# Copying turned rows out of PSUM on ScalarE, and the edge product one chunk later

### Which function is being tuned?

```python
def _L0_gnn_ref(x, adj_a, adj_b, W_sa, a_sa, W_gcnb, b_gcnb, Wa, ba, Wb, bb):
    attn_a = sigmoid(concatenate([adj_a @ x, x], axis=1) @ Wa.T + ba)
    attn_b = sigmoid(concatenate([adj_b @ x, x], axis=1) @ Wb.T + bb)
    h = x @ W_sa
    scores = (h @ a_sa[0, :Hd])[:, None] + (h @ a_sa[0, Hd:])[None, :]
    e = where(adj_a != 0, exp(-leaky_relu(scores, 0.01)), 0.0)
    x_a = (e / (sum(e, axis=1, keepdims=True) + 1e-05)) @ h
    x_b = adj_b @ (x @ W_gcnb) + b_gcnb
    return sigmoid(attn_a * x_a + attn_b * x_b)

def _L1_gnn_ref(x, adj, weight, bias, node_w, edge_w):
    node_att = softmax(x @ node_w, axis=0)
    h = x @ edge_w
    edge_att = softmax(where(adj > 0, h @ h.T, NEG_BIG), axis=1)
    return adj * (node_att * edge_att) @ (x @ weight) + bias

h = maximum(_layernorm(x), 0.0)                  # x is 3327 x 256, adj 3327 x 3327
x = x + _L0_gnn_ref(h, adj, adj, ...)
h = maximum(_layernorm(x), 0.0)
x = x + _L1_gnn_ref(h, adj, ...)
```

### Which lines change?

ScalarE instead of VectorE does all 26 copies of turned tiles out of PSUM. In the loop they stand in the same iterations as before (every fifth, from iteration 17), behind the exponentials of that iteration. The last pair is copied at score 10 in ScalarE's order; on VectorE it stood at score 6. The edge product stands in TensorE's chunk 19 instead of 18; what it waits for and what it computes stay the same.

```diff
 # ScalarE
+            def turn_copy(n):
+                act.wait_ge(turn_mm, n + 1)
+                nc.scalar.activation(ht[:, :, n * P:(n + 1) * P], tr16[n % 2][:, 0:4 * P].rearrange("p (q i) -> p q i", q=2 * KC),
+                                     ACT.Copy).then_inc(turn_out, 1)
...
                 if 2 <= k - 7 < S_GROUPS:
                     spread(k - 7)
+                if k % CPS == 2 and s >= 1:
+                    for i in tiles:
+                        turn_copy(i - UT)
...
             for i in strip_tiles(s):
                 gate_tanh(i)
                 mix_tanh(i)
+            for u in range(UT):
+                turn_copy(UT * (s - 1) + u)
...
+                if n == TURN_AT:
+                    for u in range(UT):
+                        turn_copy(T - UT + u)
 # VectorE
-            def turn_copy(n):
-
-                vec.wait_ge(turn_mm, n + 1)
-                v.tensor_copy(ht[:, :, n * P:(n + 1) * P], tr16[n % 2][:, 0:4 * P].rearrange("p (q i) -> p q i", q=2 * KC)).then_inc(turn_out, 1)
...
-                if k % CPS == 2 and s >= 1:
-                    for i in tiles:
-                        turn_copy(i - UT)
...
-            for u in range(UT):
-                turn_copy(UT * (s - 1) + u)
...
-                if n == NORM_AT - 1:
-                    for u in range(UT):
-                        turn_copy(T - UT + u)
 # TensorE
-                if k == Q_CHUNK - 6:
+                if k == Q_CHUNK - 5:
 
                     pe.wait_ge(turn_out, OT)
```

### What did one profiled run look like?

How to read it: one execution, slowest core, us unless ns; L and a number is a source line. 1 busy time by engine, 2 the same in 40 slices (tenths; PEclk the granted TensorE clock), 3 DMA queues, 4 the chain that set the end, 5 groups by cost and what they waited for, 6 DMA issues and landing times.

```text
span 487.0 us, 10599 instructions; the slowest of 8 cores (482.8 to 487.0 us)
## 1 busy us (share of the span) xinstructions
PE 445.1 (91%) x4059; PEld 369.6 (76%) x4059; DVE 444.8 (91%) x1124; ACT 336.8 (69%) x635; POOL 80.1 (16%) x118
## 2 busy tenths in 40 slices
PE   8798999969999959999999989898989999984787
PEld 8653667858888838888887878787878788883565
DVE  1899879998999986999999999999999998889984
ACT  1243669886989756897979797979797934547580
POOL 0144400102021100101010101010101000449200
PEclk9898999988999989999999999999999999998899
DMA  7829100633555542636364636464645113800001
GB/s 183 265 40 132 38 3 0 85 58 56 79 106 87 99 61 46 107 61 125 61 125 61 125 61 126 61 119 65 112 74 105 23 44 88 216 23 1 1 0 36
DMA packets 31442, 38.47 MB, mean 79 GB/s; under 512 B 1920, under 2 KB 22304, under 8 KB 31392
## 3 DMA queue, kind: packets, MB, share of 16 engines
q0 software_dynamic: 9360, 22.16, 30.2%
q1 hardware_dynamic: 21264, 14.69, 10.6%
q10 hardware_dynamic: 768, 0.95, 0.8%
HBM read 56.11 MB, written 3.83 MB: 123 GB/s over the span
## 4 chain that ended last, share of the span: by engine, by line
DVE 72%; PE 13%; issue 6%; ACT 5%; DMA 3%; SPq 0%; DVEq 0%; ACTq 0%
DVE work L822 21%; DVE work L704 18%; PE acc L226 4%; PE acc L1317 4%; DMA work<-in_x 3%; DVE mix L847 2%; DVE work L959 2%; DVE work L981 2%; DVE mix L861 2%; DVE mix L855 2%; DVE xin L882 2%; DVE stats L885 2%; DVE hparts L698 2%; DVE ht L693 2%; DVE stats L661 2%
## 5 line engine op out<-in xcount | busy, mean ns | idle before, releaser
L1191 PE MATMUL acc<-yv,work 128*128 128x258 f16 x1352 | 172.6, 275 | 10.9 <-DVE mix L861 10.8
L1203 PE MATMUL acc<-yv,work 128*128 128x257 f16 x1352 | 170.5, 274 | 1.5 <-DVE work L704 1.4
L822 DVE SCALAR_TENSOR_TENSOR work<-work,kgcol 128x256 f32<-128x256 f32 x338 | 156.4, 473 | 0.0
L1191 PEld LDWEIGHTS acc<-yv,work 128*128 128x128 f16 x1352 | 131.1, 98 | 32.9 <-DVE mix L861 13.4
L440 ACT ACTIVATE work<-work,bcol 128x256 f32<-128x256 f32 x338 | 142.2, 500 | 9.3 <-DVE work L704 8.8
L1203 PEld LDWEIGHTS acc<-yv,work 128*128 128x128 f16 x1352 | 131.5, 97 | 20.8 <-DVE work L704 2.3
L704 DVE TENSOR_TENSOR work<-work 128x1280 f16<-128x1280 f32 (+1 forms) x65 | 99.6, 1532 | 2.7 <-ACT work L448 2.7
L448 ACT ACTIVATE work<-work 128x1280 f16<-128x1280 f32 (+1 forms) x65 | 85.0, 1308 | 17.6 <-DVE work L822 16.7
L318 POOL DMA_DIRECT2D work<-in_strips x65 | 34.9, 538 | 280.4 <-DVE work L822 141.2
L226 PE MATMUL acc<-whi,ht 128*128 128x512 f16 (+3 forms) x224 | 41.9, 278 | 4.6 <-DVE ht L687 3.0
L1317 PE MATMUL acc<-work 128*128 128x257 f16 (+1 forms) x208 | 26.8, 284 | 10.5 <-DVE work L981 9.3
(11 more groups left out here) (159 smaller groups left out, 534.3 us busy)
## 6 DMA issues: line engine op xcount, KB each, us to landing
work<-in_strips POOLq DMA_DIRECT2D x52, 320.0 KB, 4.5
work<-in_strips POOLq DMA_DIRECT2D x13, 384.0 KB, 4.6
xin<-in_x SPq DMA_DIRECT2D x13, 256.0 KB, 4.8
work<-h_rows SPq DMA_DIRECT2D x2, 1536.0 KB, 13.1
h_rows<-hparts SPq DMA_DIRECT2D x13, 128.0 KB, 1.8
work<-in_x SPq DMA_DIRECT2D x2, 768.0 KB, 16.5
work<-in_x SPq DMA_DIRECT2D x1, 1280.0 KB, 18.0
h_rows<-whi SPq DMA_DIRECT2D x7, 128.0 KB, 2.2
```

Source lines behind the costliest of these rows:

```text
L822: v.scalar_tensor_tensor(out=w, in0=w, scalar=kgcol[:, j:j + 1], in1=a_ring[:, k % AR, j - a, :], op0=ALU.min, op1=ALU.mult).then_inc(mask ...
L1191: nc.tensor.matmul(bank_a(i)[:, 0:D + 2], a_ring[:, k % AR, j - a, c], yv[:, j, (Y_HI, Y_LO)[q], :], start=(j == 0 and q == 0), stop=(j == ...
L1203: mm = nc.tensor.matmul(bank_w(i)[:, 0:D + 1], x_ring[:, k % XR, q, j - a, c], yv[:, j, (V_HI, V_CROSS)[q], 0:D + 1], start=(j == 0 and q ...
```

### How fast was the old version?

| what | value |
| --- | --- |
| median of 3 runs | 488.22 us |
| the profiled execution's own time | 488.68 us |
| span of its slowest core (core 5) | 487.0 us; the eight cores 482.8 to 487.0 us |
| busy, TensorE matmul | 445.1 us (91%) |
| busy, VectorE | 444.8 us (91%) |
| busy, ScalarE | 336.8 us (69%) |
| chain that ended last, by engine | VectorE 72%, TensorE 13%, issue 6%, ScalarE 5% |
| ScalarE, eviction of 128x512 f32 from PSUM to fp16 (line 396), mean of one | 598 ns |

### What was predicted before the run?

VectorE was taken to set the pace between about 150 and 390 us, TensorE close behind. The sum was 488.2 - 5.5 (stall) - 5 (copies) + 0.7 (end), near 478.4 us; predicted 478.5 us, range 475 to 484.5 us.

### Faster or slower?

Faster: a run takes 2.4% less time than it did.

The changed kernel takes 476.49 us (474.17 to 476.82, four runs), against 487.93 us (487.46 to 488.31, four runs) before: a ratio of 0.9756 with a 95% interval of 0.9723 to 0.9788. It is faster, by some 11.4 us. Executions in which the cores of one die ran longer at a lower clock (one of 487.52 us with the copies alone, one of 513.5 us with the edge product alone) are left out of every comparison.

The account below looks back on a forecast made before the run.

Parts of the forecast that it names:

- the two waits were one stall: At the edge product, TensorE's 5.6 us wait and VectorE's 5.5 us wait are one stall, which vanishes, saving 5.5 us.
- both parts of the change were needed for the stall: At the edge product, moving one chunk on gives TensorE about 4.4 us of other work; copies also come earlier.
- VectorE's copies are worth about 5 us: In the strip loop, copies off VectorE save about 5 us, as TensorE can give back only 8.0 us of waiting.
- bound of 7.4 us: Between 150 and 390 us, VectorE's two copies per strip took 7.4 us, saved there if nothing else binds.
- ScalarE's copies cost nothing in the loop: In the loop, ScalarE pays about 1.1 us per pair but its next work has slack, so nothing is charged.
- The way to end slower: ScalarE's late work delays VectorE 0.9 us in 11 strips and the stall moves: about 492 us; slower had chance 0.04.
- the scores at the end would cost up to 1 us more: Where scores are evicted at the end, ScalarE's copies cost up to 1 us, entered as 0.7 us.

### Why was the prediction right, and where a term was off?

The forecast was 478.5 us in a range of 475 to 484.5 us, with faster as the likely side; 476.49 us was measured, against 487.93 us before.

**The main cause.** Two gains make up the result. One stall at the edge product is gone: moving that product one chunk on, with the copies left on VectorE, brought the kernel from 488.1 to 481.9 us. And VectorE, which sets the pace of the loop over the strips, does two copies fewer per strip: with the copies on ScalarE too, a strip takes 24.17 instead of 24.83 us and the kernel 476.5 us.

**That the two waits were one stall** (TensorE's 5.6 us for VectorE's copy and VectorE's 5.5 us for TensorE) was right. When the first went, the second went with it, and a kernel with only the edge product moved was shorter by 6.3 us over the strips around it. The term was put at 5.5 us, so 0.8 us too low on the trace. In the kernel before, TensorE's granted clock read 0.50 after it had stood for 5.58 us, and the edge product took 4.34 us; it took 2.27 us where no such wait stood ahead of it. Together with the ten matmuls behind it the low clock held TensorE 2.8 us longer, while VectorE waited for it; how much of the kernel's time that is was not tried by itself. The prediction took the edge product's 552 ns per matmul as it stood, and did not ask why it was so slow for its columns: 339 ns is what it takes at a granted clock of 1.00. VectorE's 5.5 us were not the whole loss either, since it stood 0.54 us once more, for a split that ScalarE made late.

**That both parts of the change were needed for the stall** was implied: the chunk's 4.4 us of other work first, the earlier copies for the rest. The two are nearly substitutes. With the copies on ScalarE alone and the edge product in its old place, TensorE waited 1.37 us, its clock stayed at 1.00, and the kernel took 476.9 us, within 0.4 us of the whole change and closer than the runs tell apart. The move, which alone is worth 6.2 us, adds by the traces 0.37 us to the copies over the strips around it.

**That VectorE's copies are worth about 5 us** had the right mechanism and was too low. The prediction took 7.4 us as the most that VectorE could save on the ten pairs copied between 150 and 390 us and cut it to 5 us, because TensorE could give back only 8.0 us of waiting and would have no slack left at the edge product. From strip 1 to strip 11 the whole change and the move alone differ by 249.46 - 243.01 = 6.45 us, or 0.64 us for each of the ten pairs copied there. The bound of 7.4 us was itself a little high: it adds up the durations of the copies, but from the start of a pair to the start of VectorE's next instruction there are 0.67 us (178.32 to 178.99 us), so ten pairs held VectorE for 6.7 us. Nearly all of this was saved. TensorE's idle time shrank from 9.22 us with the move alone to 3.24 us, so its slack was not used up; in the strips behind 254 us it was busy for 23.61 of 24.17 us. A kernel in which ScalarE copied only the first two pairs, and which had no stall, kept strips of 24.83 us and took 481.4 us; that ties the pace to VectorE's copies.

**That ScalarE's copies cost nothing in the loop** was right. A pair takes it 1.06 us, and in the strip that was looked at the next split was ready 1.6 us before VectorE took it up. The way to end slower that the prediction named, VectorE waiting some 0.9 us per strip for late splits, did not come: from 150 to 390 us VectorE waited 0.2 us for them in all. The Trainium skill, in Perfetto Trace Analysis, section Optimizing Scalar/DVE Operations, says that work which both engines can do may be worth giving to ScalarE where VectorE is saturated. This trace agrees: VectorE's copy takes 411 ns and ScalarE's 577 ns, so the work got longer, and a strip still 0.66 us shorter.

**That the scores at the end would cost up to 1 us more**, 0.7 us in the sum, did not come: from the last tile's mixing to the end both kernels took 76 us (76.35 and 76.11 us). The last three pairs of copies won next to nothing either. In the last strip VectorE's copies had filled a wait for rows that ScalarE normalises: with them it waited 0.50 us more, without them 1.16 us.

**The sum.** The terms as measured on the traces are 6.4 us for the stall and 6.5 us for the copies, 12.9 us between strip 1 and strip 11. The prediction had 5.5 and 5 us, less 0.7 us for the end, so 9.8 us. That the forecast lies only 2.0 us from the measured time is in part luck, since the metric fell by less than the traces' terms. The median of the eight cores' spans in the profiled executions fell from 483.9 to 471.5 us, 12.4 us. The metric is the slowest core's and fell by 11.4 us. In three of the four runs after, the slowest core lies some 3 us over the others (474.6, 475.0 and 474.7 us, against medians near 471.6 us); in the seven runs of the kernel before that stand beside the experiments it lies 1.5 to 2.8 us over. Which core that is changes from run to run. Its granted clock was 0.981 or 0.982 where most cores had 0.985 or 0.986, but cores with 0.978 in the same runs took only 471.8 to 472.4 us, so that the clock is the reason is not shown, and what slows this core was not tried.

### What carries over to other kernels?

When TensorE waits for a result of the engine that sets the pace, look for that engine's wait on TensorE a few us later. The two may be one stall, as here, where either an earlier producer or a later consumer ended nearly all of it, so that the two remedies did not add up. Where one engine is busy without a gap for whole strips, count what is moved off it nearly in full as long as the next engine keeps slack, and read that slack strip by strip: TensorE had 1.2 us in a late strip here (23.61 of 24.83 us), and the copies took 0.66 us. Where the engine waits anyway, as VectorE did in the last strip, moving work off it gains nothing. A copy that is slower on the other engine (577 against 411 ns) is still a gain if that engine has the time to spare.

### What did the runs show of the hardware?

A matmul stream that broke off for 5.58 us came back at a granted clock of 0.50 (1.2 GHz). The clock still read 0.50 from 184.0 to 184.5 us, 0.76 in the next half microsecond, and 1.00 from 185.0 us on, with TensorE busy throughout from 179.13 us. Breaks of 1.37 us and 1.15 us in the same place left it at 1.00. The twelve matmuls of 416 columns behind these breaks took 4.34, 2.28 and 2.28 us. The granted clock of these stretches fits two levels, 0.50 and 1.00, with mixed values (0.89, 0.73, 0.76) where a stretch holds both. The Trainium skill, in TensorE: Matmul & The Clock Gate, section The HAM clock gate, says that the gate knows only these two settings and falls to the lower one when the engine has been idle; the trace agrees. So the short waits and the long one differed by more than their lengths: the long one cost TensorE 2.8 us on top of its 5.6 us (2.07 us in the edge product, 0.72 us in the ten matmuls behind it).
